# A new fixed order of the steps on every engine of a four-layer graph network kernel

**Trace summary.** One profiled execution on the slowest core, in us unless ns is written; L12 is line 12 of the kernel. 1 busy time (PEld: TensorE's weight loads), 2 busy tenths in 40 slices (PEclk: granted clock), 3 DMA queues, 4 the chain that ended last, 5 costly groups with the idle time before them and its releaser, 6 DMA issues.

```text
span 209.4 us, 5347 instructions; the slowest of 8 cores (207.8 to 209.7 us)
## 1 busy us (share of the span) xinstructions
PE 187.2 (89%) x1808; PEld 135.3 (65%) x1808; DVE 171.1 (82%) x523; ACT 166.3 (79%) x346; POOL 49.3 (24%) x81
## 2 busy tenths in 40 slices
PE   6989999999999999999999989799999787767680
PEld 2436866678787878775488858364977575545450
DVE  6268999999998899994538798978786995899993
ACT  4658899989899898995315496279999998899970
POOL 8007001991121201223003306220031141010021
PEclk9999999999999999999999999999999999988998
DMA  3959999498994000000000000000000000000001
GB/s 101 147 179 128 136 202 263 91 87 169 112 203 71 2 3 2 3 5 0 0 3 0 0 0 5 0 0 5 0 3 14 13 16 0 0 14 3 2 16 38
DMA packets 8458, 10.64 MB, mean 51 GB/s; under 512 B 1296, under 2 KB 7184, under 8 KB 8432
## 3 DMA queue, kind: packets, MB, share of 16 engines
q1 hardware_dynamic: 5712, 7.02, 16.5%
q0 software_dynamic: 2432, 2.89, 10.0%
q10 hardware_dynamic: 288, 0.39, 0.6%
HBM read 10.30 MB, written 2.10 MB: 59 GB/s over the span
## 4 chain that ended last, share of the span: by engine, by line
PE 49%; DVE 18%; ACT 16%; issue 13%; DMA 2%; POOL 0%; POOLq 0%; DVEq 0%; ACTq 0%
PE tr_ps L974 13%; PE acc_ps L987 7%; ACT probs L1251 6%; PE work_ps L1101 5%; PE work_ps L1081 5%; DVE masked L1446 4%; PE scores_ps L1018 4%; ACT masked L1308 4%; PE work_ps L1070 3%; ACT probsT L1256 3%; DVE probsT L1452 2%; DMA xT_s<-xT_in 2%; PE gat_ps L1018 2%; PE work_ps L948 2%; PE work_ps L927 2%
## 5 line engine op out<-in xcount | busy, mean ns | idle before, releaser
L974 PE MATMUL tr_ps<-ident,probs 128*128 128x128 f32 x416 | 63.7, 279 | 8.6 <-ACT probs L1251 7.0
L974 PEld LDWEIGHTS tr_ps<-ident,probs 128*128 128x128 f32 x416 | 47.8, 142 | 24.2 <-ACT probs L1251 14.4
L1256 ACT ACTIVATE probsT<-tr_ps 128x512 f32<-128x512 f32 x74 | 42.6, 593 | 5.4 <-PE tr_ps L974 4.9
L1246 ACT ACTIVATE probs<-masked,negmax 128x512 f32<-128x512 f32 x64 | 44.7, 721 | 2.4 <-DVE negmax L1446 1.8
L1446 DVE CUSTOM_DVE_ANT_0 masked<-scores_ps,bias 128x512 f32<-128x512 f32 x51 | 34.5, 686 | 4.1 <-PE scores_ps L1018 2.5
L858 POOL TENSOR_TENSOR rstd<-mv,half_neg 128x2 f32<-128x2 f32 x16 | 12.7, 794 | 71.9 <-DVE mv L1480 71.8
L1251 ACT ACTIVATE probs<-masked 128x512 f32<-128x512 f32 x40 | 28.6, 717 | 0.2
L1101 PE MATMUL work_ps<-stack,y_parts 128*128 128x512 bf16 x96 | 23.8, 379 | 1.5 <-DVE y_parts L1568 0.5
L1308 ACT ACTIVATE masked<-masked,st 128x513 f32<-128x513 f32 x32 | 21.9, 719 | 0.7 <-DVE masked L1446 0.7
L1452 DVE COPY probsT<-tr_ps 128x512 f32<-128x512 f32 x30 | 20.4, 686 | 0.5 <-PE tr_ps L974 0.4
L865 POOL TENSOR_TENSOR rstd<-mv,half_neg 128x1 f32<-128x1 f32 x16 | 9.2, 574 | 46.7 <-DVE mv L1488 46.7
(11 more groups left out here) (223 smaller groups left out, 332.8 us busy)
## 6 DMA issues: line engine op xcount, KB each, us to landing
stack<-parts_d SPq DMA_DIRECT2D x42, 64.0 KB, 4.2
parts_d<-scratch SPq DMA_DIRECT2D x12, 128.0 KB, 4.1
adj_s<-adj_in POOLq DMA_DIRECT2D x2, 512.0 KB, 11.2
adjT_s<-adjT_in POOLq DMA_DIRECT2D x2, 512.0 KB, 11.5
rest_s<-rest_w_in SPq DMA_DIRECT2D x1, 901.0 KB, 7.7
more_s<-more_w_in SPq DMA_DIRECT2D x1, 578.0 KB, 12.0
x_s<-x_in SPq DMA_DIRECT2D x2, 256.0 KB, 15.1
out<-x_s SPq DMA_DIRECT2D x8, 64.0 KB, 1.6
```

What stands on the lines that cost most here:

```text
L974: ins = nc.tensor.transpose(tr[t % 2][:, c * P:(c + 1) * P], probs[:, t % DEEP, c * P:(c + 1) * P], ident[:])
L1246: nc.scalar.activation(probs[:, t % DEEP, :], masked[:, t % DEEP, 0:N], ACT.Exp, bias=negmax[:, t:t + 1], scale=-1.0).then_inc(exp_done, 1)
L1256: nc.scalar.activation(probsT[:, t % TURNED_DEEP], chunks(tr[t % 2]), ACT.Copy).then_inc(evac_act, 1)
```

**Timings so far.**

| | before |
|---|---|
| time, median of 3 runs | 211.4 us (211.3 to 211.41) |
| span of the profiled execution, by core | 207.8 to 209.7 us |
| TensorE matmul busy | 187.2 us (89%) |
| VectorE busy | 171.1 us (82%) |
| ScalarE busy | 166.3 us (79%) |
| GpSimd busy | 49.3 us (24%) |
| chain that ended last | PE 49%, DVE 18%, ACT 16%, issue 13% |

**Reference program.**

```python
# x (16, 512, 128) float32, adj (16, 512, 512) int32, symmetric, with the diagonal
def layer0(x, adj):                 # 8 heads of 16, dense mask, softmax over 512 columns
    q, k, v = heads(x @ Wqkv.T + bqkv)
    scores = where(allowed, einsum('bhqd,bhkd->bhqk', q * scale, k), -inf)
    ctx = einsum('bhqk,bhkd->bhqd', softmax(scores), v)
    x = layernorm(x + ctx @ Wo.T + bo)
    return layernorm(x + relu(x @ W1.T + b1) @ W2.T + b2)
def layer1(x, relation):            # one mask for each of 4 relations, a product with each, then weights
    masks = relation == 1..4
    return einsum('rbnd,rdo->bno', einsum('rbnm,bmd->rbnd', masks, x), weight) + bias
def layer2(h, adj):                 # graph attention, 1 head
    Wh = h @ W
    e = leaky_relu((Wh @ a1)[:, None] + (Wh @ a2)[None, :])
    return softmax(where(adj > 0, e, NEG)) @ Wh
def layer3(h, adj):                 # graph attention, 4 heads of 32
    ...
for layer in (layer0, layer1, layer2, layer3):
    x = layernorm(x + layer(x))
return x
```

**Patch.** The planner, with its release times, urgencies and chains, is removed. In its place stands a stored result: a start time in hundredths of a microsecond for every step (`STARTS`) and the engine of every step (`ENGINES`, where a letter names the engine). `in_order()` sorts the steps by those starts and lays them out on the engines; it also puts in the filling matmuls where the stored times leave TensorE a gap. The list of steps, what each waits for, the buffers and their number stay. The costs of the steps are changed too (they now serve only to compute the ends, and with them the gaps). One need is made explicit: the load of the transposed adjacency of graph 0 comes behind the last part of graph 1's queries and keys and behind graph 1's adjacency sum.

```diff
-    "exp": {SCALAR: 0.65}, "evac": {SCALAR: 0.49, VECTOR: 0.61}, "sums_out": {SCALAR: 0.33}, "ctxT_out": {SCALAR: 0.33},
+    "exp": {SCALAR: 0.62}, "evac": {SCALAR: 0.49, VECTOR: 0.61}, "sums_out": {SCALAR: 0.28}, "ctxT_out": {SCALAR: 0.28},
...
-RELEASE = {("qk", 0): 4.7, ("v", 0): 6.0, ("b3w", 0): 17.0, ("qk", 1): 15.0, ("v", 1): 15.0, ("adj_sum", 1): 41.0,
...
-TO_STACK = 17.0
-SYM_RELEASE = (9.5, 12.5, 15.0, 17.0)
...
-            add("load_adjT", b, 0)
+            add("load_adjT", b, 0, ("qk_lo", 1, 1), ("adj_sum", 1, 0))
...
-def release(step):
...
-def plan():
...
-URGENCY = {
-    "adj_sum": 101, "adj_sum 0": -130.5, "adj_sum 1": 20, "augment": 8, "augment 0": 29.5, "augment 1": 37,
...
-SPARED = 0
-HASTE = 55
-SLACK = 0.042
-PLANNED, USES = plan()
...
+def in_order():
+    needs = list(all_needs())
+    start = {step: t / 100 for step, t in zip(needs, STARTS)}
+    name = {"t": TENSOR, "s": SCALAR, "v": VECTOR, "g": GPSIMD, "y": "sync"}
+    on = {step: name[e] for step, e in zip(needs, ENGINES)}
+    end = {step: start[step] + COSTS[step[0]][on[step]] for step in needs}
+    order, uses, turned, free_at = [], ([], []), [], 0.0
+    for step in sorted(needs, key=start.get):
         stage, b, n = step
+        if on[step] == TENSOR:
+            gap = start[step] - free_at
+            fill = int(gap * WARM_SHARE / WARM_COST)
+            if fill and gap > WARM_GAP and not turned and free_at > 0:
+                order.append((TENSOR, "first_warm", 0, fill))
+            elif fill and gap > WARM_GAP and len(turned) >= 2 and end["evac", turned[-2][1], turned[-2]] + HOP < free_at:
+                order.append((TENSOR, "warm", 0, (len(turned), fill)))
+            free_at = end[step]
+        for ring, opening in enumerate((opens, gat_opens)):
+            use = opening(stage, b, n)
+            if use:
+                uses[ring].append((b, use[0]))
+        if stage in ("turn", "back"):
+            turned.append(n)
+        order.append((on[step], *step))
+    return order, uses
+STARTS = [
+    4550, 4860, 1070, 1133, 1454, 1517, 2059, 2293, 3053, 3638, 500, 614, 698, 787, 868, 600, 714, 798, 887, 991,
+    961, 1041, 1124, 1204, 1225, 1305, 1291, 1371, 1388, 1468, 1572, 1706, 1686, 1787, 1800, 1888, 1768, 1888, 1964,
+    820, 931, 1357, 1390, 1520, 1638, 1839, 1506, 1579, 1659, 1752, 1842, 1528, 1645, 1725, 1945, 2064, 1550, 1781,
...
+    18517, 18609, 18114, 18221, 18520, 18679, 18738, 18914, 19134, 19213, 19323, 19458, 19668, 18297, 18457, 18689,
+    18782, 19023, 18365, 18626, 18773, 18866, 18963, 18487, 18835, 18961, 19103, 19165, 18670, 18898, 19072, 19165,
+    19227, 19307, 19423, 19476, 19499, 19634, 19711,
+]
+ENGINES = (
+    "ggtvtvtvtvtsvsvtsvsvtstststststvtstsvtvtvtvststvstvtvststvstvttvststvststvststvstvtstvststvststvstvt"
...
+)
+PLANNED, USES = in_order()
 
 
 SCHEDULE = [(TENSOR, "first_warm", 0, WARMING)] + PLANNED

```

More of the change, by code:

```diff
@@ L64 @@
 COSTS = {
[L65 to L68, removed]
+    "score": {TENSOR: 0.22}, "turn": {TENSOR: 0.48}, "sum": {TENSOR: 1.02}, "ctx": {TENSOR: 0.45}, "ctxT": {TENSOR: 0.4},
@@ L69 @@
+    "wo": {TENSOR: 0.45}, "x1T": {TENSOR: 0.27}, "up": {TENSOR: 0.87}, "down": {TENSOR: 0.88}, "rel": {TENSOR: 0.44},
+    "relout": {TENSOR: 0.88}, "y1T": {TENSOR: 0.26}, "targets": {TENSOR: 0.45}, "targets3": {TENSOR: 0.45}, "wh": {TENSOR: 0.46},
+    "sum2": {TENSOR: 0.95}, "y2T": {TENSOR: 0.25}, "h3": {TENSOR: 0.55}, "sum3": {TENSOR: 1.02},
     "pv3T": {TENSOR: 0.12},
-    "exp": {SCALAR: 0.65}, "evac": {SCALAR: 0.49, VECTOR: 0.61}, "sums_out": {SCALAR: 0.33}, "ctxT_out": {SCALAR: 0.33},
-    "x1T_out": {SCALAR: 0.33}, "up_out": {SCALAR: 0.78, VECTOR: 0.79}, "split_hi": {SCALAR: 0.33},
@@ L72 @@
-    "split_mid": {SCALAR: 0.36},
-    "rel_out": {SCALAR: 0.52, VECTOR: 0.62}, "y1T_out": {SCALAR: 0.33}, "wh_out": {SCALAR: 0.55, VECTOR: 0.5}, "y2T_out": {SCALAR: 0.33},
-    "targets_out": {SCALAR: 0.52}, "prelu": {SCALAR: 0.62}, "pv3": {SCALAR: 0.17},
+    "exp": {SCALAR: 0.62}, "evac": {SCALAR: 0.49, VECTOR: 0.61}, "sums_out": {SCALAR: 0.28}, "ctxT_out": {SCALAR: 0.28},
+    "x1T_out": {SCALAR: 0.28}, "up_out": {SCALAR: 0.8, VECTOR: 0.79}, "split_hi": {SCALAR: 0.31},
+    "split_mid": {SCALAR: 0.3},
@@ L75 @@
+    "rel_out": {SCALAR: 0.52, VECTOR: 0.62}, "y1T_out": {SCALAR: 0.28}, "wh_out": {SCALAR: 0.55, VECTOR: 0.5}, "y2T_out": {SCALAR: 0.33},
+    "targets_out": {SCALAR: 0.52}, "prelu": {SCALAR: 0.63}, "pv3": {SCALAR: 0.22},
     "qk_hi": {SCALAR: 0.65}, "qk_mid": {SCALAR: 0.55}, "qk_rest": {VECTOR: 0.7}, "qk_lo": {VECTOR: 0.63},
-    "b3w": {VECTOR: 0.2}, "prep": {TENSOR: 0.8}, "prep_out": {VECTOR: 1.0}, "qk": {TENSOR: 0.95}, "select": {TENSOR: 0.66}, "sym": {TENSOR: 0.52}, "load_adjT": {GPSIMD: 0.9}, "augment": {GPSIMD: 0.4}, "adj_sum": {GPSIMD: 6.0},
+    "b3w": {VECTOR: 0.13}, "prep": {TENSOR: 0.57}, "prep_out": {VECTOR: 0.75}, "qk": {TENSOR: 1.0}, "select": {TENSOR: 0.66}, "sym": {TENSOR: 0.52}, "load_adjT": {GPSIMD: 0.8}, "augment": {GPSIMD: 0.35}, "adj_sum": {GPSIMD: 6.1},
@@ L77 @@
     "select_out": {SCALAR: 0.52, VECTOR: 0.62}, "v": {TENSOR: 1.0},
     "v_out": {VECTOR: 0.6},
[L79 to L84, removed]
@@ L85 @@
-    "rstd": {GPSIMD: 0.75}, "block_rstd": {GPSIMD: 0.65}, "residual0": {GPSIMD: 2.6},
+    "mask": {VECTOR: 0.61}, "bias0": {VECTOR: 0.62}, "ctx_out": {VECTOR: 0.65},
+    "wo_out": {VECTOR: 0.34}, "stats": {VECTOR: 0.71}, "center": {VECTOR: 0.54}, "norm": {VECTOR: 0.55},
+    "down_out": {VECTOR: 0.35},
+    "split_rest": {VECTOR: 0.42}, "split_lo": {VECTOR: 0.38}, "rel_masks": {VECTOR: 0.6}, "relout_out": {VECTOR: 0.34},
+    "masks": {VECTOR: 1.35}, "h3_out": {VECTOR: 0.52},
+    "pv2": {VECTOR: 1.03}, "pv3_out": {VECTOR: 1.3}, "block_norm": {VECTOR: 0.34},
@@ L86 @@
+    "rstd": {GPSIMD: 0.73}, "block_rstd": {GPSIMD: 0.62}, "residual0": {GPSIMD: 2.85},
     "residual1": {GPSIMD: 0.7}, "residual2": {GPSIMD: 0.7}}
 HOP = 0.2
-RELEASE = {("qk", 0): 4.7, ("v", 0): 6.0, ("b3w", 0): 17.0, ("qk", 1): 15.0, ("v", 1): 15.0, ("adj_sum", 1): 41.0,
-           ("rel_masks", 0): 73.0, ("rel_masks", 1): 82.0, ("load_adjT", 0): 60.0, ("wo", 0): 30.0, ("residual1", 0): 66.0, ("down", 0): 68.0,
-           ("augment", 0): 70.0, ("residual0", 0): 30.0, ("residual0", 1): 34.0}
@@ L366, in plan @@
-def plan():
[L369 to L385, removed]
-        stage, b, n = step
[L388 to L443, removed]
-        if stage == "score" or (stage == "mask" and n[0]):
-            tiles.append(n)
-        if stage == "prelu":
-            at[stage] = at.get(stage, TILES0) + 1
-        elif stage in ("mask", "exp", "turn", "evac"):
-            at[stage] = at.get(stage, 0) + 1
-        if opens(stage, b, n):
-            name, (freed_by, k) = opens(stage, b, n)
-            uses[WORKS].append((b, name))
-            frees[WORKS].append((freed_by, b, k))
-        if gat_opens(stage, b, n):
-            name, (freed_by, k) = gat_opens(stage, b, n)
-            uses[GATS].append((b, name))
-            frees[GATS].append((freed_by, b, k))
-        order.append((start, engine, *step))
-        done[step] = free_at[engine] = start + length
-        engine_of[step] = engine
-        ready.remove(step)
-        for s in after[step]:
-            unmet[s] -= 1
-            if not unmet[s]:
-                ready.append(s)
-    assert len(done) == len(needs)
-    return [step for _start, *step in order], uses
@@ L471 @@
-URGENCY = {
-    "adj_sum": 101, "adj_sum 0": -130.5, "adj_sum 1": 20, "augment": 8, "augment 0": 29.5, "augment 1": 37,
-    "b3w": -44.5, "b3w 0": -122, "b3w 1": -12, "bias0": -33.5, "bias0 0": -23.5, "bias0 1": 65,
-    "block_norm": 99.5, "block_norm 0": -8.5, "block_norm 1": 101.5, "block_rstd": -73, "block_rstd 0": 22,
[25 rows of a table removed]
-    "prep": -92, "prep 0": 71.5, "prep 1": 81, "prep_out": 90.5, "prep_out 0": -41.5, "prep_out 1": 132,
[3 rows of a table removed]
-    "qk_mid": 14, "qk_mid 0": 67, "qk_mid 1": 77.5, "qk_rest": 142, "qk_rest 0": -18.5, "qk_rest 1": 47,
[13 rows of a table removed]
-    "select_out": -47.5, "select_out 0": 31, "select_out 1": 157, "split_hi of half 0": -111,
[11 rows of a table removed]
-    "sums_out 1": -46.5, "sym": 4, "sym 0": 20, "sym 1": 126, "targets": -5.5, "targets 0": -27, "targets 1": -26,
[23 rows of a table removed]
@@ new lines @@
+STARTS = [
[56 rows of a table added]
+]
+ENGINES = (
+    "ggtvtvtvtvtsvsvtsvsvtstststststvtstsvtvtvtvststvstvtvststvstvttvststvststvststvstvtstvststvststvstvt"
+    "vststtvstvtvststvststvststtvststvststvstvtvstststvststvstvtvststvstvtstvststvststvststvstvttvststvst"
+    "stvststvstststvtstvvvgvgtststvttvvvgvvgvgsvsvtvtstvvvgvgtstststtvvvgvvgvgsvsvvvvvttttttsttttttsttttt"
+    "tsttttttsttvvgvttvvgvvgtstvtststvsststvgvvsststvgvvsststvgvvsststvgvtstvtstvtstststsvsstvvsstsvsstvv"
+    "sstststvgvvsstsvsstvvsstvvsstststvgvvsstsvsstsvsstvvsstststvgvvsstsvsstvvsstvvsstvtstvgvggvtsvsvtsvs"
```

(6 more changed lines are left out.)

**Estimate beforehand.** TensorE was taken to bound the kernel up to 110 us, with no engine full for long behind that. Filling idle time was to save 0.5 + 3.2 + 1.0 = 4.7 us, so 211.4 - 4.7 = 206.7 us, range 202.5 to 210.5 us.

**Effect.** Slower: a run takes 0.59% more time than it did.

The kernel after took 212.42 us (median of 6; 212.2 to 213.73), the kernel before 211.45 us (6 runs beside it): a ratio of 1.0059, 95% interval 1.0034 to 1.0084. It is slower by about 0.6%: little, but the whole interval lies above 1. 206.7 us was forecast.

A forecast was written before the change was run, and what follows sets the result against it.

The forecast's parts named there:

- 0.5 us before 110 us: From 30 to 110 us, TensorE busy 78.97 of 80 us: a new order takes out about 1 us at most, 0.5 counted.
- 3.2 us of ScalarE's idle time from 110 to 150 us: 110 to 150 us: tile work fills a quarter of ScalarE's 12.7 us idle, shortening the full stretch behind by 3.2 us.
- a few steps that come later than the list assumes: In-order engine lists: late steps hold up everything behind, eating the 4.7 us and 1.5 more: 212.9 us; slower has chance 0.09.
- the forecast's third term: 170 to 180 us: of ScalarE's 1.5 us gap, perhaps two thirds, 1.0 us, is gained.
- the tiles: Graph 0's layer 2 and 3 tiles start earlier, graph 1's layer 1 between them, bringing forward graph 1's layer 2; no size given.
- TensorE for full from 30 to 110 us: TensorE bounds the kernel there, busy 78.97 of 80 us, so reordering removes at most about 1 us plus the filling matmuls.

**Why the prediction was wrong.**

The forecast was 206.7 us, 4.7 us less than before, from idle time to be filled: 0.5 us before 110 us, 3.2 us of ScalarE's idle time from 110 to 150 us and 1.0 us from 170 to 180 us. The measured time was 212.42 us, against 211.45 us before.

**The main cause.** The new list of GpSimd puts the load of graph 0's transposed adjacency ahead of the inverse deviation of graph 0's first norm. The load's step waits for the last of graph 1's query and key copies, which land at about 58 us. So a 0.75 us step whose input was there at 53 us started at 58.78 us; VectorE then waited 3.95 us for it and TensorE 2.01 us. With that load alone moved one place back, the kernel took 208.93 us, 3.5 us less than 212.42 us and 1.1% less than before. With the load moved ahead in the old order, that order took 216.69 us in place of 211.54.

**The step that failed** was to cost the change by idle time alone and to put the waits inside the lists at nothing. The forecast did name them in general, "a few steps that come later than the list assumes", with 212.9 us and a chance of 0.09. That is the mechanism that was found; that its time lies near the measured one is luck, since its 1.5 us above the time before was worked out from no wait. The diff and the trace before held the particular one: the stored start of the load is 48.60 us, its step waits for the copies, and in the trace before the same wait ended at 59.30 us. The stored start of the inverse deviation right behind it is 52.43 us. A stored start 10 us ahead of the landing that the step waits for is a stall for whatever stands behind it. The planner that was removed had kept the load back: its table of release times has `("load_adjT", 0): 60.0`. In its place stand a stored start and a need. The need (the last part of the queries and keys, and graph 1's adjacency sum) is weaker than the wait in the step's code, which is for the landing of the copies made from that part.

**The clock was left out.** Behind the stall, six of eight cores ran TensorE at 1.2 in place of 2.4 GHz for 3.4 us from 60 to 63 us on; before had no such fall ahead of 185 us. With ten filling matmuls in the stall the fall was gone, and on one chip the time went from 213.63 to 211.9 us and the mean span from 209.59 to 208.49 us. So on that chip the clock cost 1.1 us in the mean and 1.7 us on the slowest core. It comes on top of the wait: on another chip the kernel with the stall kept and the clock held took 212.43 us and the one with the load moved back 208.93 us, 3.5 us apart with no fall near 61 us in either. The unchanged kernel took 212.42 us on one chip and 213.63 us on another, so the sum of the two is known only to about 1 us.

The Trainium skill, "TensorE: Matmul & The Clock Gate", section "Terms", puts the penalty of a slow stretch at about its length times one minus the granted share. By that rule an estimate for core 4 of the unchanged kernel, with a granted clock of 0.87 and 0.79 in two stretches of 5 us, is 1.7 us (5 x 0.13 + 5 x 0.21). The trace agrees there: from the late inverse deviation to the mask of head 6 of graph 1, a step of layer 0 a few microseconds behind it, that core took 7.53 us, where all but one of the cores of the filled kernel took 5.99. On other cores a fall of the same 3.4 us cost less, down to 0.7 us, and one of 6.8 us cost 2.1; the measurement decides.

**The gain was not where the forecast put it.** With the load moved back, the new order is faster than before by 3.2 us in the mean span of the cores (205.40 against 208.59 us) and by 2.6 us in the time of the slowest. In the mean over the profiled cores, the mask of head 6 of graph 1 starts at 61.8 in place of 65.1 us. From there to the inverse deviation of graph 0's last norm of layer 1 it is 45.9 in place of 47.05 us. From there to the last inverse deviation it is 94.2 in place of 93.9 us, and the final store adds 0.3 us. So the new order reaches the middle of the kernel 4.5 us earlier, where the forecast had 0.5 us, and is not faster behind it.

That does not mean that the idle time behind stayed empty. The new order has some steps of graph 1's layer 0 behind that point, among them 40 of the 512 matmuls of probabilities with values, and TensorE's busy time without filling matmuls goes from 75.9 to 77.9 us there, VectorE's from 79.8 to 84.1 us, in nearly the same time. ScalarE's stays, 78.0 and 78.1 us, and on ScalarE the forecast had counted. From 170 to 180 us ScalarE is busy for 9.91 us in the unchanged kernel, where it was 8.52 before, and still the stretch up to the last inverse deviation is no shorter (93.8 for 93.9 us): the gap of the forecast's third term was filled without a gain. Nor did the tiles come as the forecast said: even with the load moved back, graph 0's first tile of layer 2 comes 6.5 us earlier (112.7 for 119.2 us), but its tiles of layer 3 only 2.1 us in the mean, less than the lead of 4.5 us that they start from.

The forecast held TensorE for full from 30 to 110 us because it was busy 78.97 of 80 us. Busy time did not show the room: up to the inverse deviation named above TensorE was busy for 103.75 us without fillers before, and for 98.9 us with the load moved back. 2.0 us of that is the work moved behind. Why the rest went is not shown.

**Why the slowest core lost more than the mean.** In the runs of after, the mean span of all cores was 208.91 us and the mean of the slowest core 210.58; in 17 runs of before, on another chip, it was 208.59 and 209.48. The mean core lost 0.3 us and the slowest 1.1 us. The stall ends with the landing of the copies, which differs by up to 1.8 us between the cores of one execution (57.2 to 59.0 us), and the clock falls on some cores and not on others. The two cores without the fall were the fastest of the profiled execution, 206.7 and 206.9 us; they were also the two whose copies landed first, so both causes meet on them.

**What the wait is for.** With the wait removed and the list unchanged, the kernel took 213.85 us: the load then competes with the copies, and a score that waits for them moved from 57.74 to 61.36 us on the same core. The Trainium skill, "DMA: Bandwidth & Descriptors", section "Issuing engines are not separate DMA queues", says that transfers started by different engines run on the same 16 DMA engines and interleave. The trace agrees: the load is issued by GpSimd and the copies by SyncE, and from the issue of the last copy to its landing it is 5.9 us in place of 4.2 in the mean of the cores.

**What stays open.** With the load moved back, the start of the last mask still lags its stored time by 4.4 us on core 3, with 0.4 us at the mask of head 6 and 0.7 us at 107 us; the lag grows in the attention of layers 2 and 3. A stored cost of 0.62 us for the exponential, where two in a row start 0.70 us apart there in the trace before, would explain part. That was only argued, and no run tested it.

**What to carry to other kernels.**

On an engine that runs its list in order, a step that waits for a transfer is a wait for everything behind it: for each such step, compare the place in the list with the landing time in the trace, and put the step behind whatever is ready earlier. Give a planner every wait that the step's code has, not only its data, and when a planner is replaced, look for the waits that its tables stood for. When TensorE hangs on such a stall, count the clock's fall as well, and judge the slowest core, since a wait on a landing widens the spread between the cores.

**What the runs showed of the hardware.**

- In the stall TensorE was idle for 2.01 us at a stretch on six cores and for 1.73 and 1.75 us on two (core 3 of the six: busy for 2.87 of 5 us), behind a long stretch at 2.4 GHz. On the six the clock fell to 1.2 GHz for 3.4 us, on the two it did not, with the same instructions. On the six the mask of head 6 came 6.7 to 7.5 us behind the inverse deviation, on the two 6.0 us. In a second execution of the same kernel it fell on all eight, on two of them for 6.8 us.
- The landing of the same copies differed by 1.8 us between the cores of one execution (56.9 to 58.7 us). In each of two executions (with the load moved back, and with the wait removed) one core issued its last copy 2.1 to 5.2 us ahead of the others, and these cores had the shortest spans, 203.4 and 204.2 us.
